# Pairwise products of features: a 2 MB store of half the rows of sixteen batches in place of eight whole batches

## The diff under test

A group is now sixteen batches, and a store holds one half (h) of the 256 rows of all sixteen: partition (b, q) holds sixteen rows of batch b, and the eight partitions of a batch make 128 KB that lie together in the output. A pass makes one group with two stores, h = 0 and then h = 1, and all 30 passes are alike. For each step TensorE runs two matmuls of 256 columns with 64 stationary columns each, which write partitions 0 to 63 (first eight batches) and 64 to 127 (other eight) of the same PSUM bank; two steps fill a bank. The spreads become three matmuls of 256 columns: two for `moving`, one for VectorE's rows. The Gram rows are kept for both halves; those of h = 1 are made within the first pass.

```diff
-    SETS = 2
+    GROUP = 2 * SET
+    TILES = GROUP // SET
+    GROUPS = B // GROUP
-    PASSES = [((1, 0, g),) for g in range(PER_CHUNK)]
-    PASSES += [((m, r, g), (m + 1, r, g)) for m in range(0, LANES, SETS) for r in range(P // CHUNK)
-               for g in range(PER_CHUNK) if m + r > 0]
+    PASSES = range(GROUPS - HEAD_BATCHES // GROUP)
-    RUNS = F // RUN
+    RUNS = P // RUN
+    PER_BANK = 2
+    SET_BANKS = MADE_STEPS // PER_BANK
+    PASS_BANKS = H * SET_BANKS
-    MID = 4
+    MID = 3
...
-                    b = eight(k, s) * SET
-                    sp.dma_start(inter_out[b:b + SET, :].rearrange("b (q f) -> q b f", q=RUNS),
-                                 inter[:, slot_of(k, s), :]).then_inc(stored[slot_of(k, s)], DMA)
+                    b = group(k) * GROUP
+                    sp.dma_start(inter_out[b:b + GROUP, h * P * F:(h + 1) * P * F].rearrange("b (q f) -> b q f", q=RUNS),
+                                 inter[:, slot_of(k, h), :]).then_inc(stored[slot_of(k, h)], DMA)
...
-            def spread_sets(k, to):
-                (m, r, g), sets = PASSES[k][0], len(PASSES[k])
-                rows = slice(r * CHUNK, (r + 1) * CHUNK)
-                pe.matmul(to[:, 0:sets, :].rearrange("p s f -> p (s f)"), pick[rows, g, :, :].rearrange("p k c -> p (k c)"),
-                          x_all[rows, m:m + sets, :].rearrange("p s f -> p (s f)"),
-                          start=True, stop=True).then_inc(spread, 1)
+            def spread_x(k, to, picks):
+                m, n = group(k) * GROUP // P, group(k) * GROUP % P
+                rows = slice(n // CHUNK * CHUNK, (n // CHUNK + 1) * CHUNK)
+                return pe.matmul(to, picks[rows, :], x_all[rows, m, :], start=True, stop=True)
+
+            def spread_sides(k):
+                at = group(k) * GROUP % CHUNK // SET
+                for g in range(TILES):
+                    mm = spread_x(k, SIDES_SPREAD[:, g, :], pick[:, at + g, :, :].rearrange("p k c -> p (k c)"))
+                mm.then_inc(sides_spread, 1)
+
+            def spread_rows(k):
+                at = group(k) * GROUP % CHUNK
+                spread_x(k, ROWS_SPREADS[k % 2][:, 0, :],
+                         rows_pick[:, at:at + GROUP, :].rearrange("p b q -> p (b q)")).then_inc(rows_spread, 1)
...
-            def make_step(k, a):
-                sets = len(PASSES[k])
-                pe.matmul(STEPS[(k * MADE_STEPS + a) % len(STEPS)][:, 0:sets, :].rearrange("p s f -> p (s f)"),
-                          fixed[:, a, :, :].rearrange("p q c -> p (q c)"),
-                          moving[k % 2][:, 0:sets, :].rearrange("p s f -> p (s f)"),
-                          start=True, stop=True).then_inc(made, 1)
+            def make_bank(k, a):
+                h, first = a // SET_BANKS, a % SET_BANKS * PER_BANK
+                for u in range(PER_BANK):
+                    for g in range(TILES):
+                        mm = pe.matmul(STEPS[(k * PASS_BANKS + a) % len(STEPS)][g * P // TILES:(g + 1) * P // TILES, u, :],
+                                       fixed[:, first + u, h, :, :].rearrange("p c q -> p (c q)"), moving[k % 2][:, g, :],
+                                       start=True, stop=True)
+                mm.then_inc(made, 1)
...
             def make_pass(k):
                 pe.wait_ge(sides_ready, k + 1)
-                for a in range(MADE_STEPS):
+                for a in range(PASS_BANKS):
                     pe.wait_ge(act_moved, act_steps(k, a) - len(STEPS))
-                    make_step(k, a)
+                    make_bank(k, a)
                     if a == MID - 1 and k < LAST:
+                        spread_sides(k + 1)
                         pe.wait_ge(dve_filled, set_number(k, 0))
-                        spread_sets(k + 1, SPREADS[(k + 1) % 2])
+                        spread_rows(k + 1)
...
-                    for t in range(GRAM_STEPS):
-                        if s * GRAM_STEPS + t == len(sets) * GRAM_STEPS // 2 and k < LAST:
-                            dve.wait_ge(spread, k + 2)
-                            make_sides(k + 1, SPREADS[(k + 1) % 2])
+                    if h == 0:
+                        dve.wait_ge(rows_spread, k + 1)
+                    else:
+                        if k == 0:
+                            move_gram(1, LATE_GRAMS)
+                        if k < LAST:
+                            make_sides(k + 1)
...
+                    for t in range(GRAM_STEPS):
+                        fill = dve.scalar_tensor_tensor(inter[:, slot_of(k, h), t * F:(t + 1) * F],
+                                                        ROWS_SPREADS[k % 2][:, 0, :], scale(k, h, t),
+                                                        gram[:, h, t, :], ALU.mult, ALU.mult)
```

More of the change, by code:

```diff
@@ L83, in pairwise_interactions @@
         x_all = sb("x_all", [P, LANES, F])
-        x_rows = sb("x_rows", [ROWS, SET, F])
-        x_steps = sb("x_steps", [ROWS, RUN, RUNS, SET])
+        x_rows = sb("x_rows", [ROWS, GROUP, P])
+        x_steps = sb("x_steps", [ROWS, RUN, GROUP, RUNS])
         w_rows = sb("w_rows", [P, F])
@@ L97, in pairwise_interactions @@
         pick = sb("pick", [P, PER_CHUNK, K, SET])
+        rows_pick = sb("rows_pick", [P, CHUNK, RUNS])
         block_mask = sb("block_mask", [P, SET])
@@ L100, in pairwise_interactions @@
         vT = sb("vT", [P, F])
-        gram_sides = sb("gram_sides", [P, GRAM_PAIR, RUNS, SET])
-        gram = sb("gram", [P, GRAM_STEPS, F])
-        fixed = sb("fixed", [P, MADE_STEPS, RUNS, SET])
+        gram_sides = sb("gram_sides", [P, H, GRAM_PAIR, GROUP, RUNS])
+        gram = sb("gram", [P, H, GRAM_STEPS, F])
+        fixed = sb("fixed", [P, MADE_STEPS, H, SET, RUNS])
         scales = sb("scales", [P, RUN, ROWS])
-        moving = [sb(f"moving{n}", [P, SETS, F]) for n in range(2)]
+        moving = [sb(f"moving{n}", [P, TILES, F]) for n in range(2)]
         inter = sb("inter", [P, SLOTS, RUN * F])
@@ L151, in pairwise_interactions, with set_number, slot_of, stores_before @@
         AT = HEAD_STEPS * (HEADS - 2)
-        SPREADS = [bank[AT % RING], bank[(AT + 4) % RING]]
+        SIDES_SPREAD = bank[AT % RING]
         GRAMS = [EXTRA] + [bank[(AT + n) % RING] for n in (-2, -1, 1)]
-        STEPS = [bank[(AT + n) % RING] for n in (2, 3)] + GRAMS
+        STEPS = [bank[(AT + n) % RING] for n in (2, 3)] + GRAMS[0:3]
+        ROWS_SPREADS = [bank[(AT + 4) % RING], GRAMS[3]]
+        LATE_GRAMS = [GRAMS[2], GRAMS[3], STEPS[0], STEPS[1]]
         def act_steps(k, a):
[L158 to L175, removed]
+            return MOVED + k * PASS_BANKS + a + 1
+        def set_number(k, h):
+            return H * k + h
+        def slot_of(k, h):
+            return (HEADS // HEAD_STORES + set_number(k, h)) % SLOTS
+        def stores_before(k, h):
+            n = set_number(k, h)
+            return n // SLOTS + (HEAD_STORES if slot_of(k, h) < HEADS // HEAD_STORES else 0)
+        def group(k):
+            return HEAD_BATCHES // GROUP + k
+        def scale(k, h, t):
+            n = h * GROUPS + group(k)
+            return scales[:, t, n:n + 1]
         idle_zeroed = sem("idle_zeroed")
@@ L207, in pairwise_interactions @@
         head_sides_ready = sem("head_sides_ready")
-        spread = sem("spread")
+        sides_spread = sem("sides_spread")
+        rows_spread = sem("rows_spread")
         sides_ready = sem("sides_ready")
@@ L225, in _ @@
             load_pair(sp, 1, 1)
-            sp.dma_start(x_rows[:, :, :], x.rearrange("(p c) f -> p c f", c=SET)).then_inc(x_rows_loaded, DMA)
+            for h in range(H):
+                sp.dma_start(x_rows[h * GROUPS:(h + 1) * GROUPS, :, :],
+                             x.rearrange("(n b) f -> n b f", b=GROUP)[:, :, h * P:(h + 1) * P]).then_inc(x_rows_loaded, DMA)
             sp.dma_start(x_all[:, :, :], x.rearrange("(m p) f -> p m f", p=P)).then_inc(x_all_loaded, DMA)
@@ L253, in _ @@
                     sp.dma_start(linear_out.rearrange("(m p) f -> p m f", p=P), linear[:, :, :]).then_inc(linear_stored, DMA)
[L255 to L258, removed]
-                    b = eight(k, s) * SET
-                    sp.dma_start(inter_out[b:b + SET, :].rearrange("b (q f) -> q b f", q=RUNS),
-                                 inter[:, slot_of(k, s), :]).then_inc(stored[slot_of(k, s)], DMA)
+            for k in PASSES:
+                for h in range(H):
+                    sp.wait_ge(act_moved, act_steps(k, (h + 1) * SET_BANKS - 1))
+                    sp.wait_ge(dve_filled, set_number(k, h) + 1)
+                    b = group(k) * GROUP
+                    sp.dma_start(inter_out[b:b + GROUP, h * P * F:(h + 1) * P * F].rearrange("b (q f) -> b q f", q=RUNS),
+                                 inter[:, slot_of(k, h), :]).then_inc(stored[slot_of(k, h)], DMA)
             sp.wait_ge(linear_stored, DMA)
@@ L264, in _ @@
             for i in range(SLOTS):
```

(160 more changed lines are left out.)

4 lines of the change are left out of this document (3 added, 1 removed).

## The computation

```python
def reference(x, w, v):              # x [512, 256], w [256], v [256, 16]
    linear = w * x
    vv = v @ v.T                     # [256, 256]
    inter = jnp.einsum('bi,bj,ij->bij', x, x, vv)
    return jnp.concatenate([linear, inter.reshape(512, -1)], axis=1)
```

## Baseline

| | before |
|---|---|
| median of 3 runs | 340.25 us (338.34 to 340.62) |
| profiled execution: time, span | 340.77 us, 339.0 us |
| TensorE busy | 270.9 us (80%) |
| VectorE busy | 228.2 us (67%) |
| ScalarE busy | 197.0 us (58%) |
| HBM written | 134.74 MB, 402 GB/s moved over the span |
| 2 MB stores | 60, median 28.7 us from issue to landing |

### Profiler output for the unedited kernel

The page is one execution under the profiler, slowest core; times in us unless marked ns, Lnnn a source line. Parts: engine busy times, 40 slices in busy tenths (PEclk is TensorE's granted clock), DMA queues, the critical chain, the costliest instruction groups (busy, mean ns, idle before and its releaser), DMA issues.

```text
span 339.0 us, 2882 instructions
## 1 busy us (share of the span) xinstructions
PE 270.9 (80%) x766; PEld 118.1 (35%) x766; DVE 228.2 (67%) x547; ACT 197.0 (58%) x503; POOL 13.6 (4%) x20
## 2 busy tenths in 40 slices
PE   8999999999999888888987988898888899830000
PEld 6767644334334333323332432333332233300000
DVE  6878888888888667766776776677677668740000
ACT  2668788887667765555676555567755556760000
POOL 6710000000000000000000000000000000000000
PEclk9999999999999999999998999999999999995555
DMA  6999999999999999999999999999999999999993
GB/s 172 385 375 354 279 328 402 427 427 429 419 423 424 433 431 425 422 425 428 429 426 426 423 427 425 427 422 425 429 429 426 422 427 427 428 425 425 433 404 170
DMA packets 14800, 136.35 MB, mean 402 GB/s; under 512 B 1568, under 2 KB 2944, under 8 KB 7040
## 3 DMA queue, kind: packets, MB, share of 16 engines
q1 hardware_dynamic: 14464, 135.91, 97.8%
q10 hardware_dynamic: 320, 0.26, 0.3%
HBM read 1.43 MB, written 134.74 MB: 402 GB/s over the span
## 4 chain that ended last, share of the span: by engine, by line
DMA 57%; PE 24%; ACT 5%; issue 1%; SPq 1%; DVE 1%; ACTq 0%; DVEq 0%
DMA out_dram<-inter 57%; PE banks L422 16%; ACT inter L545 5%; PE banks L356 3%; PE banks L413 3%; PE banks L331 1%; SPq L260 1%; DMA v_sb<-in_L_rec_v_dram 1%; DVE inter L624 0%; PE banks L377 0%; PE banks L436 0%; PE banks L474 0%; PE banks L348 0%; PE banks L481 0%; PE banks L338 0%
## 5 line engine op out<-in xcount | busy, mean ns | idle before, releaser
L422 PE MATMUL banks<-moving,fixed 128*128 128x512 f32 (+1 forms) x512 | 221.4, 580 | 29.1 <-ACT inter L545 29.1
L545 ACT ACTIVATE inter<-banks,scales 128x256 f32<-128x256 f32 x480 | 184.5, 509 | 97.1 <-issue 78.1
L624 DVE SCALAR_TENSOR_TENSOR inter<-banks,scales,gram 128x256 f32<-128x256 f32 x480 | 192.6, 476 | 24.2 <-DMA out_dram<-inter 24.0
L422 PEld LDWEIGHTS banks<-moving,fixed 128*128 128x128 f32 x512 | 93.5, 190 | 154.8 <-ACT inter L545 76.4
L576 DVE TENSOR_TENSOR moving<-banks,vT 128x512 f32<-128x512 f32 (+1 forms) x32 | 21.1, 658 | 43.8 <-DMA out_dram<-inter 33.6
L356 PE MATMUL banks<-x_all,pick 32*128 32x512 f32 (+1 forms) x64 | 34.1, 613 | 0.0
L356 PEld LDWEIGHTS banks<-x_all,pick 32*128 32x128 f32 x64 | 9.4, 182 | 21.9 <-issue 21.0
L413 PE MATMUL banks<-sides 32*128 32x256 f32 x112 | 10.8, 406 | 0.0
L523 ACT ACTIVATE inter<-banks 128x512 f32<-128x512 f32 x14 | 7.6, 594 | 5.0 <-PE banks L413 5.0
L602 DVE COPY inter<-banks 128x512 f32<-128x512 f32 x14 | 9.0, 686 | 2.0 <-PE banks L413 1.9
L413 PEld LDWEIGHTS banks<-sides 32*128 32x128 f32 x112 | 7.8, 191 | 1.3 <-issue 0.7
(11 more groups left out here) (40 smaller groups left out, 23.2 us busy)
## 6 DMA issues: line engine op xcount, KB each, us to landing
out_dram<-inter SPq DMA_DIRECT2D x60, 2048.0 KB, 28.7
out_dram<-inter SPq DMA_DIRECT2D x6, 1024.0 KB, 7.9
out_dram<-inter SPq DMA_DIRECT2D x4, 256.0 KB, 3.2
out_dram<-inter SPq DMA_DIRECT2D x2, 512.0 KB, 3.7
x_rows<-in_r_x_dram SPq DMA_DIRECT2D x1, 512.0 KB, 5.4
x_all<-in_r_x_dram SPq DMA_DIRECT2D x1, 512.0 KB, 6.2
out_dram<-linear SPq DMA_DIRECT2D x1, 512.0 KB, 12.1
w_rows<-in_L_rec_w_dram ACTq DMA_DIRECT2D x1, 128.0 KB, 5.5
```

The costliest lines, as they stand in the source:

```text
L422: pe.matmul(STEPS[(k * MADE_STEPS + a) % len(STEPS)][:, 0:sets, :].rearrange("p s f -> p (s f)"), fixed[:, a, :, :].rearrange("p q c -> p ...
L545: move = act.activation(inter[:, slot_of(k, s), t * F:(t + 1) * F], STEPS[(k * MADE_STEPS + a) % len(STEPS)][:, s, :], ACT.Copy, scale=sca ...
L624: fill = dve.scalar_tensor_tensor(inter[:, slot_of(k, s), t * F:(t + 1) * F], SPREADS[k % 2][:, s, :], scales[:, t, eight(k, s):eight(k, s ...
```

## Expected

The store queue was taken as the limit, 340 us if only that counted. About 4.7 us would be saved in the slow stretch, with TensorE's 8.8 us a pass under the stores' 9.8 us: 335.5 us, range 328 to 352 us.

## On the chip

Change in run time: +2.0%.

| | before | after |
|---|---|---|
| median | 339.72 us (338.34 to 340.62) | 346.14 us (345.95 to 346.57) |
| span of the profiled execution | 339.0 us | 344.4 us |
| instructions in the trace | 2882 | 6029 |
| TensorE busy | 270.9 us | 284.6 us |

The ratio after to before is 1.0195, with a 95% interval of 1.0155 to 1.0234. The change made the kernel slower by 6.4 us; 335.5 us and a faster kernel had been forecast.

The account below looks back on a forecast made before the run.

Parts of the forecast that it names:

- The stores are the limit, the bytes stay equal: Store queue, 59 to 330 us: transfers near 427 GB/s, 9.8 us per 4.19 MB pass; alone, time stays 340 us.
- The new order of addresses ends most of the slow stretch from 34 to 59 us, 4.7 us: Stores before the two-set passes: slow from how concurrent addresses fall; new order avoids most, saving 4.7 of at most 5.4 us.
- The column tiles run side by side, 8.8 us a pass, under the 9.8 us of the stores: TensorE per pass: 64 instructions of 256 columns, 7.3 us with two column tiles overlapping, plus about 1.5 us for three spreads.
- The way to a slower kernel is TensorE as the limit, 349 us: Column tiles on TensorE carry overhead, a pass costs about 10.2 to 10.5 us; chance 0.28 of slower by over 1%.

## Afterwards

### Why the prediction was wrong

**The main cause.** The changed kernel is 6.4 us slower because its program is longer, not because of what it computes or where it stores. TensorE's four matmuls of 256 columns for each bank need 2306 matmul and 2306 weight-load instructions in place of 766 each, and they are loaded while the kernel runs, in 18 blocks of 16 KB in place of 6, through the DMA engines that also do the stores. Store packets are slowed while a block is loaded: from 100 to 300 us 112 of them took over 0.7 us, before 37, with a median of 0.61. Two of the sixteen engines fall behind: the slowest lands a store every 5.07 us, in place of 4.95, and ends 5.3 us after the fourteenth, in place of 1.9. With the small matmuls alone put into the kernel before, its stores as they were, it took 1.34% longer (0.61 to 2.07%); with the matmuls merged again in the changed kernel, everything else kept, it took 339.9 us, 0.9985 of the kernel before; and with nothing but idle instructions added to an idle engine the kernel before took 1.06% longer (0.50 to 1.63%), again with two late engines, though part of that trace's loss came before its first 2 MB store had landed.

**Step by step.**

- *The stores are the limit, the bytes stay equal.* Right, but read too coarsely. The mean of 427 GB/s is that of sixteen engines; what sets the end is the slowest of them. In the kernel before the difference was small (the 8th of a store's sixteen landings came every 4.92 us, the 16th every 4.95), so the mean looked like the limit.
- *The new order of addresses ends most of the slow stretch from 34 to 59 us, 4.7 us.* Wrong. The three slices read 273, 333 and 396 GB/s, from 279, 328 and 402, and with the new addresses alone in the kernel before the time was 340.23 us (ratio 0.9991, 0.9955 to 1.0027). The stretch does not hang on which of these two patterns is stored. What makes it slow was not found. The Trainium skill, in "DMA: Bandwidth & Descriptors", under Latency and other measured facts, tells in its row on HBM row pitches at large powers of two of copies between HBM tensors that fall to about half rate when each partition's row lies 4 MiB from the next. No run here has such a pitch; between the pitches of 16 KB and of 257 KB of the outer pieces here no difference could be measured.
- *The column tiles run side by side, 8.8 us a pass, under the 9.8 us of the stores.* Right: 7.06 us for the 64 instructions and 1.49 us for the spreads, 8.55 us. The Trainium skill says in "TensorEngine Tiling (Array Packing)", Key Properties, that different tiles can load weights and multiply in parallel; the trace agrees, since the 64 instructions of 256 columns took 7.06 us and not the 14.6 us of one after the other.
- *The way to a slower kernel is TensorE as the limit, 349 us.* A slower kernel came near that time, by another way. TensorE never was the limit after 146 us, and merging its matmuls brought the time back while TensorE's share of the chain stayed at 41%. That 346.1 us lies within the stated range of 328 to 352 us is luck: the upper part of the range stood for TensorE as the limit.
- *What was missing.* The prediction counted the 64 instructions of a pass as time on TensorE, and not as bytes. The page showed a queue of kind "instruction" with 6 packets of 16 KB. At 0.61 us for a store packet of that size (a store gives an engine eight in 4.9 us), 12 more packets would be 7.3 us on one engine that carried them all, an estimate; the blocks themselves took 0.88 to 0.96 us in the trace, and 6.4 us more were measured in all.

**What stays open.** The trace does not name the DMA engine of a packet. Where store packets can be joined into the sequence of one engine by their times, the ones slowed by successive blocks belong to different engines: the engine slowed by the block at 169 us of the changed kernel shows no packet slowed like that at the seven blocks that follow. So it is not shown that the blocks ride on the two engines that fall behind, nor why two do. With 16 idle waits after each of TensorE's steps, eight more blocks slowed store packets too (91 over 0.7 us from 100 to 300 us), yet no engine fell behind; that kernel took 1.89% longer (1.32 to 2.46%), and in its trace the loss lies before the tenth 2 MB store had landed. Of the 5.5 us by which the changed kernel's last landing came later, 2.1 us were lost by the other fourteen engines as well; how much of that is the loading was not separated.

### What to carry to other kernels

Where stores keep all DMA engines busy to the end, the length of the program is traffic too: in three kernels here each 16 KB of instructions cost about 0.3 to 0.5 us (6.4 us for 12 blocks of TensorE's program, 4.6 us for 11, and 3.6 us for 128 KB of GpSimd's, of which its trace leaves 2.5 us to the blocks). In a fourth kernel, with eight more blocks, the landings showed no such loss, so this is a size to look for and no fixed price. So before a matmul is split into four, count its instructions, and look at the packets of kind "instruction" beside the busy times. And where a transfer is shared by sixteen engines, read its end from the last landing and the slices of the tail, not from the mean rate.

### What the runs showed of the hardware

- The instructions of engines are loaded during the run, in packets of 16 KB on one queue and 8 KB on the other, and slow the stores' packets: over 0.7 us took 37 of some 5200 where 104 KB were loaded from 100 to 300 us, and 112 where 240 KB were; 4000 waits that did nothing, on an engine off the critical path, made the kernel 1.06% longer.
- Two column tiles of 64 columns with different moving data overlapped without loss: 0.110 us for each 256-column instruction (7.06 us / 64), where one of full width had taken 0.228 us.
